# Gather products part by part over the groups of a half, and values turned with a group's 32 columns side by side

## The chip, the cores and the metric

One core of a Trainium2 chip runs the kernel. The metric is the device time of one execution in microseconds (us); less is better. The engines are TensorE (PE, with its weight loads shown apart as PEld), VectorE (DVE), ScalarE (ACT), GpSimd (POOL) and SyncE (SP), which issues most transfers. Each runs its own list of instructions in order and waits for the others on semaphores.

## The reference

Six residual blocks follow each other on a tensor of 2 x 512 tokens x 256: a feed-forward part F0, an attention A, F0 again, a feed-forward part F1, a state-space scan M, and F1 again. The change lies in the attention A:

```python
keys = jnp.einsum('bsd,hd->bhs', x, Wk)               # 128 heads
v = jnp.einsum('bsd,ed->bse', x, Wv).reshape(B, S, H, dv).transpose(0, 2, 1, 3)   # dv = 2
k_idx = jnp.argsort(keys, axis=-1)
v_sorted = jnp.take_along_axis(v, k_idx[..., None], axis=2)
top_vals = v_sorted[:, :, -k:, :]                     # k = 32
bot_vals = v_sorted[:, :, :k, :]
attn_top = jax.nn.softmax(q[..., None] * top_keys[:, :, None, :], axis=-1)
out_top = jnp.einsum('bhsk,bhkd->bhsd', attn_top, top_vals)
```

For each head the 32 largest and the 32 smallest keys are found, and the values (two numbers per position) at these 32 positions are fetched. This fetch is what the kernel calls the gather.

## The kernel before

**Order of work.** All engines walk one list, `SCHEDULE`, and each issues what is its own of every step. The attention has four rounds n = 0 to 3 (two batches times two sets of 64 heads, top and bottom halves on 128 partitions). Each round has the steps `keys` (DVE finds the 32 positions), `turn` (DVE turns the values), `hots` (DVE makes the one-hot rows), `lay` (ACT) and a transfer on SP that lays them into `OHB`, `cast` twice (ACT and POOL split the values in parts), `gather` twice (PE), `values` (DVE), and then `arg` (scores, PE, L1595), the exponentials (ACT, L933), `pv` (PE, L1607) and `ot` (PE, L1617). The rounds overlap: the gather of round n + 1 stands between the `arg` and `pv` steps of round n.

**The gather.** A position in 0..511 is split in a = position // 32 (16 values) and b = position % 32. The values of a head are f32; to be exact enough in bf16 they are split in three bf16 parts `V3[0..2]`, each 128 x 1024. ACT makes `V3[0]` out of `VB` (L1005, counts `vb_ready` up), POOL subtracts it from `VB` (L729), ACT makes `V3[1]` (L1005, `vb_ready` again), POOL makes `V3[2]` (L731, `v3_ready`). The 1024 columns are 2 numbers c x 16 values a for each of 32 groups g. `gather(n, i)` takes half i, 16 groups, into one PSUM bank: for each group three products, one per part, add into the same 32 columns of the bank. The stationary operand `ohb[:, gg]` is 128 x 128 bf16, whose columns lie 32 elements (64 bytes) apart in SBUF; it is loaded anew for every product. The moving operand is 128 x 32 bf16. So a half has 48 loads and 48 products, and the kernel has 8 halves, 384 of each. All of them have the line L1574.

In before the moving operand is `v3[k][:, :, :, gg]` of a tile with columns ordered (c a g): its 32 columns also lie 64 bytes apart. `turn_values` (L1260) writes `VB` in this order: two transposes of 32 x 32 blocks per round, 128x512 f32 each, whose writes run over neighbouring f32 addresses.

**What waits.** Before its first half a gather waits for the four transfers of `OHB` (`onehot_in`) and for all three parts (`v3_ready`). After each half DVE multiplies the bank with the mask of a (`pick_values`, L1271), sums (L1276) and copies into `VM` (L1286) in pairs of neighbouring elements, 32 elements from pair to pair; `pv` waits for the last copy. The next round's first `cast` waits until the last half is done, and the next `turn` waits for `v3_ready`.

Of the kernel before, what the change touches and what calls it, by code (L numbers as in the profile page):

```python
# [24 lines left out]
G32 = 32  # L25
# [324 lines left out]
def program(nc, x, cst, gu_idx, down_idx, lut, w_ug, w_dn, su_ug, su_dp, ws_ug, ws_dp,  # L350
# [7 lines left out]
    with ctx:  # L358
# [108 lines left out]
        VB = ht(0, 0, 2 * S)  # L467
# [4 lines left out]
        V3 = [part(S).bitcast(bf16) for _ in range(3)]  # L472
# [87 lines left out]
        vb_ready = sem("vb_ready")  # L560
        v_rest_ready = sem("v_rest_ready")
        v3_ready = sem("v3_ready")
# [521 lines left out]
        def _(dve):  # L1084
# [167 lines left out]
            def turn_values(n):  # L1252

                b, s = n // SETS, n % SETS
                if n:
                    dve.wait_ge(v3_ready, n)
                vb = VB.rearrange("p (c a g) -> p c a g", c=2, a=16)
                for c in range(2):
                    copied(dve, f"v{c}", b)
                    ins = nc.vector.transpose(vb[:, c, :, :], V[b][s][c].rearrange("p (a b) -> p a b", b=32))  # L1260
                ins.then_inc(v_turned, 1)
# [109 lines left out]
            v3 = DTV.rearrange("p (t h) -> p t h", t=T)  # L1371
# [37 lines left out]
            for kind, *at in SCHEDULE:  # L1409
# [30 lines left out]
                elif kind == "tap":  # L1440

                    b, c, back = at
                    if back == 1:
                        dve.wait_ge(conv_ready, CT * b + c + 1)
                    src = full(dve, "conv", b, c)
                    ins = nc.vector.scalar_tensor_tensor(  # L1446
                        XC[:, c, back:S], src[:, 0:S - back], CW[:, c, DCONV - 1 - back:DCONV - back],
                        XC[:, c, back:S], ALU.mult, ALU.add)
# [19 lines left out]
                elif kind == "coef":  # L1468

                    copied(dve, "G", at[0])  # L1470
                    for t in range(T):
                        ins = nc.vector.scalar_tensor_tensor(COEF[:, t * NH:(t + 1) * NH], v3[:, t, :], GCC[:, t:t + 1], SKIP[:, :],
                                                             ALU.mult, ALU.add)
# [14 lines left out]
        def _(pe):  # L1488
# [74 lines left out]
            def gather(n, i):  # L1563

                if i == 0:
                    pe.wait_ge(onehot_in, 64 * (n + 1))
                    pe.wait_ge(v3_ready, n + 1)
                v3 = [v.rearrange("p (c a g) -> p c a g", c=2, a=16) for v in V3]
                ohb = OHB.rearrange("p (k j g) -> p g (k j)", g=G32, k=4)
                dst = begin("gat", n, i)  # L1570
                for g in range(16):
                    gg = 16 * i + g
                    for k in range(3):
                        ins = nc.tensor.matmul(dst[:, g * 32:(g + 1) * 32], ohb[:, gg],  # L1574
                                               v3[k][:, :, :, gg], start=(k == 0), stop=(k == 2))
                done(ins, "gat", n, i)

            def reorder(n):
# [76 lines left out]
            for kind, *at in SCHEDULE:  # L1655
                if kind == "front":
                    front(*at)
                elif kind == "foldug":

                    i = at[0]  # L1660
                    c, n = i // 4, i % 4
                    if i == 0:
                        pe.wait_ge(wug_in, 32)
                    dst = begin("foldug", i)
                    for k in range(KD):
                        ins = nc.tensor.matmul(dst[:, :], NHAD if (c and k) else HAD, WUGRAW[k][:, n * 512:(n + 1) * 512],  # L1666
                                               start=(k == 0), stop=(k == KD - 1))
                    done(ins, "foldug", i)
                elif kind == "folddn":

                    i = at[0]
                    if i == 0:
                        pe.wait_ge(wdn_in, 32)
                    dst = begin("folddn", i)
                    done(nc.tensor.matmul(dst[:, :], HAD, WDN[:, 2 * i:2 * i + 2, :].rearrange("p m n -> p (m n)"),
                                          start=True, stop=True), "folddn", i)
# [18 lines left out]
                elif kind == "oT":  # L1695
                    b = at[0]
                    pe.wait_ge(oh_ready, SETS * (b + 1))
                    for k in range(2):
                        dst = begin("oT", b, k)
                        for t in range(T):  # L1700
                            ins = nc.tensor.transpose(dst[:, t * P:(t + 1) * P], OH[:, t * D + k * P:t * D + (k + 1) * P], IDENT)
                        done(ins, "oT", b, k)
                elif kind == "conv":
                    b, c = at
                    dst = begin("conv", b, c)
                    for k in range(KD):
                        ins = nc.tensor.matmul(dst[:, :], WIN[:, k, DI + c * P:DI + (c + 1) * P], XT[b][:, k, :],  # L1707
                                               start=(k == 0), stop=(k == KD - 1))
                    done(ins, "conv", b, c)
                elif kind == "dt":  # L1710
# [4 lines left out]
                    dst = begin("dt", b)  # L1715
                    for t in range(T):
                        for k in range(KD):
                            ins = nc.tensor.matmul(dst[:, t * NH:(t + 1) * NH], XT[b][:, k, t * P:(t + 1) * P],
                                                   WIN[:, k, DI + CONVC:DI + CONVC + NH], start=(k == 0), stop=(k == KD - 1))
                    done(ins, "dt", b)  # L1720
                elif kind == "z":
                    b, t = at
                    dst = begin("z", b, t)
                    for k in range(KD):
                        ins = nc.tensor.matmul(dst[:, :], XT[b][:, k, t * P:(t + 1) * P], WIN[:, k, 0:DI],  # L1725
                                               start=(k == 0), stop=(k == KD - 1))
                    done(ins, "z", b, t)
                elif kind == "G":
                    b = at[0]
                    pe.wait_ge(xc_ready, CT * (b + 1))  # L1730
                    dst = begin("G", b)
                    for t in range(T):
                        ts = slice(t * P, (t + 1) * P)
                        ins = nc.tensor.matmul(dst[:, ts], XC[:, 4, ts], XC[:, 5, ts], start=True, stop=True)
                    done(ins, "G", b)
                    dst = begin("BT", b)
                    for t in range(T):
                        ts = slice(t * P, (t + 1) * P)
                        ins = nc.tensor.transpose(dst[:, ts], XC[:, 4, ts], IDENT)
                    done(ins, "BT", b)  # L1740
                elif kind == "xt":
                    b, t = at
                    dst = begin("xt", b, t)
                    for c in range(4):
                        ins = nc.tensor.transpose(dst[:, c * P:(c + 1) * P], XC[:, c, t * P:(t + 1) * P], IDENT)
                    done(ins, "xt", b, t)
                elif kind == "cum":

                    b, i = at
# [3 lines left out]
                    dst = begin("cum", b, i)  # L1753
                    for j in range(2 * i, min(2 * i + 2, NCUM)):
                        col = C_CUM + j * P
                        ins = nc.tensor.matmul(dst[:, (j - 2 * i) * T * NH:(j - 2 * i + 1) * T * NH], CST[:, col:col + P], DTA,
                                               start=True, stop=True)
# [90 lines left out]
```

## Time and profile before

| | us |
|---|---|
| median of 3 runs | 633.53 (630.69 to 635.12) |
| profiled execution, its time | 629.77 |
| its span, first to last instruction | 628.0 |
| PE busy | 560.2 |
| DVE busy | 392.1 |
| ACT busy | 211.6 |
| POOL busy | 188.0 |
| L1574, the gather products, busy | 27.1, 384 of them |

The page has one row per engine with 40 equal slices of the span (15.7 us each, a digit is tenths), a row with TensorE's granted clock, the chain of work that ended last, and groups of instructions by line. The attention takes the slices from about 110 to 225 us. The profiled execution is 3.8 us below the median of the runs.

### The profile page before, as it was taken

Reading aid. Unit: us, or ns where it says so; the run is one execution under the profiler, and the core shown is the slowest. Engines: PE = TensorE matmul, PEld = TensorE weight load, DVE = VectorE, ACT = ScalarE, POOL = GpSimd, SP = SyncE. Lnnn points to the kernel's source line nnn. Section 1 sums busy time; section 2 is a strip of 40 time slices with the busy share of each in tenths; the row PEclk is TensorE's granted clock in tenths of the full one; section 3 lists DMA queues with packets and bytes.
Section 4 is the critical chain, followed back from the end, with each engine's and each line's share of the span. In section 5 each row is a group of like instructions: output and inputs, shape, how many; then the busy total and the mean of one; then the engine's idle time right before and its main releaser. Section 6 shows DMA issues by size and latency. Waiting matters only on the chain.

```text
span 628.0 us, 7000 instructions
## 1 busy us (share of the span) xinstructions
PE 560.2 (89%) x2476; PEld 359.7 (57%) x2476; DVE 392.1 (62%) x715; ACT 211.6 (34%) x365; POOL 188.0 (30%) x177
## 2 busy tenths in 40 slices
PE   0789899969999988999999999978866997999997
PEld 0334347526574544867788866744323644578886
DVE  7978995897894483345561385365897667553220
ACT  0332120666556457212461255401224511221220
POOL 1100004033126223307532064437360754710000
PEclk9999999977885689999999999998998998999999
DMA  8600100000000000000200000000000000000000
GB/s 325 215 0 1 50 1 1 1 18 18 1 18 18 1 1 2 0 2 0 89 0 1 2 1 1 0 0 1 1 0 1 1 2 0 1 1 1 33 2 33
DMA packets 7106, 13.18 MB, mean 21 GB/s; under 512 B 2032, under 2 KB 5152, under 8 KB 6560
## 3 DMA queue, kind: packets, MB, share of 16 engines
q1 hardware_dynamic: 4480, 7.43, 3.6%
q10 hardware_dynamic: 2592, 5.30, 2.3%
q8 instruction: 20, 0.33, 0.2%
q14 instruction: 14, 0.11, 0.1%
HBM read 10.64 MB, written 1.05 MB: 19 GB/s over the span
## 4 chain that ended last, share of the span: by engine, by line
PE 71%; DVE 16%; ACT 6%; issue 4%; POOL 2%; DMA 0%; DVEq 0%; SPq 0%; POOLq 0%; ACTq 0%
PE bank L1560 21%; PE bank L1649 19%; PE bank L1766 5%; PE bank L1574 4%; PE bank L1595 4%; PE bank L1707 2%; DVE U L1116 2%; PE bank L1725 2%; PE bank L1607 2%; PE bank L1516 2%; DVE U L1123 2%; DVE U L1446 1%; PE bank L1505 1%; PE bank L1666 1%; DVE XH L1156 1%
## 5 line engine op out<-in xcount | busy, mean ns | idle before, releaser
L780 POOL TENSOR_TENSOR U<-HT,U 128x512 f32<-128x512 f32 x54 | 59.5, 1124 | 76.1 <-DVE HT L1466 34.0
L1766 PE MATMUL bank<-U 128*128 128x512 f32 x96 | 49.9, 626 | 14.1 <-DVE bank L1379 6.3
L1649 PE MATMUL bank<-WDN,HT 128*128 128x256 f32 x256 | 56.6, 379 | 0.0
L1560 PE MATMUL bank<-XTH,WUGH 128*128 128x512 f32 x128 | 55.5, 434 | 0.0
L1311 DVE SCALAR_TENSOR_TENSOR HT<-bank,WSUG,SG 128x512 f32<-128x512 f32 x32 | 23.9, 751 | 48.4 <-PE bank L1560 39.7
L1649 PEld LDWEIGHTS bank<-WDN,HT 128*128 128x128 f32 x256 | 48.5, 190 | 7.9 <-issue 1.4
L1379 DVE TENSOR_TENSOR bank<-bank,U 128x512 f32<-128x512 f32 x54 | 37.6, 698 | 24.4 <-PE bank L1766 20.8
L1560 PE MATMUL bank<-XTL,WUGH 128*128 128x512 f32 x128 | 50.4, 394 | 0.0
L1560 PE MATMUL bank<-XTH,WUGL 128*128 128x512 f32 x128 | 50.3, 393 | 0.0
L794 POOL TENSOR_TENSOR RSTD<-VEPS,NHALF 128x4 f32<-128x4 f32 x12 | 14.0, 1166 | 111.5 <-DVE VEPS L1145 111.5
L1560 PE MATMUL bank<-XT,WGHOST 128*128 128x512 f32 (+1 forms) x96 | 43.0, 596 | 4.7 <-DVE WGHOST L1128 2.1
L922 ACT ACTIVATE SG<-bank,WSUG 128x512 f32<-128x512 f32 x32 | 22.0, 686 | 71.2 <-PE bank L1560 66.8
L1649 PE MATMUL bank<-WGHOST,HT 128*128 128x256 f32 (+1 forms) x192 | 44.6, 386 | 1.1 <-DVE HT L1307 1.1
L1649 PEld LDWEIGHTS bank<-WGHOST,HT 128*128 128x128 f32 (+1 forms) x192 | 35.2, 189 | 10.7 <-issue 6.3
L1766 PEld LDWEIGHTS bank<-U 128*128 128x128 f32 x96 | 17.6, 197 | 38.3 <-issue 30.9
L1201 DVE SCALAR_TENSOR_TENSOR X<-bank,X 128x512 f32<-128x512 f32 x20 | 13.8, 690 | 40.6 <-PE bank L1649 40.5
L1595 PE MATMUL bank<-U 32*128 32x512 f32 x128 | 31.6, 862 | 4.3 <-ACT U L902 3.3
L1307 DVE TENSOR_TENSOR HT<-bank,SG 128x512 f32<-128x512 f32 (+1 forms) x24 | 16.4, 687 | 29.6 <-PE bank L1560 23.5
L1560 PEld LDWEIGHTS bank<-XT,WGHOST 128*128 128x128 f32 (+1 forms) x96 | 16.7, 179 | 31.1 <-issue 25.7
L918 ACT ACTIVATE SG<-bank 128x512 f32<-128x512 f32 (+1 forms) x24 | 14.3, 598 | 57.3 <-PE bank L1560 53.6
L1505 PE MATMUL bank<-CST,XH 128*128 128x128 f32 x96 | 14.2, 296 | 21.2 <-DVE XH L1156 21.2
L1574 PEld LDWEIGHTS bank<-U 128*128 128x128 bf16 x384 | 26.4, 159 | 6.5 <-issue 6.5
(210 smaller groups left out, 1106.8 us busy)
## 6 DMA issues: line engine op xcount, KB each, us to landing
U<-in_w_ug ACTq DMA_DIRECT2D x2, 1024.0 KB, 11.2
U<-in_w_in SPq DMA_DIRECT2D x1, 1344.0 KB, 5.6
U<-in_gu_idx SPq DMA_DIRECT2D x1, 1120.0 KB, 8.8
X<-in_x SPq DMA_DIRECT2D x2, 512.0 KB, 10.5
WDN<-in_w_dn ACTq DMA_DIRECT2D x2, 512.0 KB, 13.9
U<-HT SPq DMA_DIRECT2D x16, 64.0 KB, 2.0
CST<-in_cst ACTq DMA_DIRECT2D x1, 892.0 KB, 11.2
U<-in_down_idx SPq DMA_DIRECT2D x1, 640.0 KB, 19.5
```

Source lines behind the costliest of these rows:

```text
L780: nc.gpsimd.tensor_tensor(W[n % WBUFS].rearrange("p (h c) -> p h c", c=HP), xd, ft.unsqueeze(2).to_broadcast([P, NH, HP]), ALU.mult).then_ ...
L918: ins = nc.scalar.activation(SG[u % 2][0:rows, :], src[0:rows, :], ACT.Silu)
L922: ins = nc.scalar.activation(SG[u % 2][:, :], src[:, :], ACT.Silu, scale=WSUG16[:, M1 + m:M1 + m + 1])
L1307: ins = nc.vector.tensor_tensor(HT[b][0:rows, m, :], src[0:rows, :], SG[u % 2][0:rows, :], ALU.mult)
L1311: ins = nc.vector.scalar_tensor_tensor(HT[b][:, m, :], src[:, :], WSUG16[:, m:m + 1], SG[u % 2][:, :], ALU.mult, ALU.mult)
L1379: nc.vector.tensor_tensor(heads(src[:, :]), heads(src[:, :]), spread(FQ, lv - 1, t), ALU.mult).then_inc(freed, 1)
L1505: ins = nc.tensor.transpose(dst[:, t * P:(t + 1) * P], XH[:, t, k * P:(k + 1) * P], IDENT)
L1560: ins = nc.tensor.matmul(dst[0:rows, :], w, xt, start=(t == 0), stop=(t == len(terms) - 1))
L1574: ins = nc.tensor.matmul(dst[:, g * 32:(g + 1) * 32], ohb[:, gg], v3[k][:, :, :, gg], start=(k == 0), stop=(k == 2))
L1595: done(nc.tensor.matmul(dst[:, :], AW[n % 2][heads, i * P:(i + 1) * P], QS[b][s][heads, :], start=True, stop=True), "arg", n, i, quad)
L1649: ins = nc.tensor.matmul(dst[:, i * D:(i + 1) * D], lhs(2 * j + i), rhs, start=(m == 0 and i == 0), stop=(m == last and i == 1), skip_grou ...
L1766: done(nc.tensor.matmul(dst[:, :], GM4[:, t, lv, :], W[n % WBUFS] if lv else XDT[b][:, t, :], start=(t == 0 and lv == LEVELS - 1), stop=Tr ...
```

## The change

The values are turned so that the tile's columns are ordered (g c a): the 32 columns of one group are neighbours. For this the two transposes of a round write with a step of 32 f32 elements (128 bytes) from one element to the next. The casts and subtractions run over whole tiles and stay as they are. In the gather the loop over the parts is now outside and that over the 16 groups inside, each part waits for itself alone, and the accumulation is marked as one over the whole bank: the first product of the bank starts it and the last one stops it. The number and shapes of products and loads stay.

```diff
@@ turn_values
-                vb = VB.rearrange("p (c a g) -> p c a g", c=2, a=16)
+                vb = VB.rearrange("p (g c a) -> p c a g", c=2, a=16)
                 for c in range(2):
                     copied(dve, f"v{c}", b)
                     ins = nc.vector.transpose(vb[:, c, :, :], V[b][s][c].rearrange("p (a b) -> p a b", b=32))
@@ gather
                 if i == 0:
                     pe.wait_ge(onehot_in, 64 * (n + 1))
-                    pe.wait_ge(v3_ready, n + 1)
-                v3 = [v.rearrange("p (c a g) -> p c a g", c=2, a=16) for v in V3]
+                v3 = [v.rearrange("p (g ca) -> p g ca", g=G32) for v in V3]
                 ohb = OHB.rearrange("p (k j g) -> p g (k j)", g=G32, k=4)
                 dst = begin("gat", n, i)
-                for g in range(16):
-                    gg = 16 * i + g
-                    for k in range(3):
-                        ins = nc.tensor.matmul(dst[:, g * 32:(g + 1) * 32], ohb[:, gg],
-                                               v3[k][:, :, :, gg], start=(k == 0), stop=(k == 2))
+                for k in range(3):
+                    if i == 0 and k < 2:
+                        pe.wait_ge(vb_ready, 2 * n + k + 1)
+                    elif i == 0:
+                        pe.wait_ge(v3_ready, n + 1)
+                    for g in range(16):
+                        gg = 16 * i + g
+                        ins = nc.tensor.matmul(dst[:, g * 32:(g + 1) * 32], ohb[:, gg], v3[k][:, gg, :],
+                                               start=(k == 0 and g == 0), stop=(k == 2 and g == 15), skip_group_check=True)
                 done(ins, "gat", n, i)
```

## Rows read from the trace of the kernel before

**Rows 1.** Page: TensorE's granted clock in 40 slices, in tenths of full speed.
```profile
PEclk9999999977885689999999999998998998999999
```

**Rows 2.** Page: the chain that ended last, shares of the span.
```profile
PE 71%; DVE 16%; ACT 6%; issue 4%; POOL 2%; DMA 0%; DVEq 0%; SPq 0%; POOLq 0%; ACTq 0%
PE bank L1560 21%; PE bank L1649 19%; PE bank L1766 5%; PE bank L1574 4%; PE bank L1595 4%; PE bank L1707 2%; DVE U L1116 2%; PE bank L1725 2%; PE bank L1607 2%; PE bank L1516 2%; DVE U L1123 2%; DVE U L1446 1%; PE bank L1505 1%; PE bank L1666 1%; DVE XH L1156 1%
```

**Rows 3.** Chain in order of time, 110 to 225 us: start, length, what.
```profile
142.19 6.14 PE bank L1574 x96
...
158.72 1.07 PE bank L1595 x8
159.78 1.00 PE bank L1607 x8
160.78 3.54 PE bank L1574 x48
...
166.39 2.89 PE bank L1574 x48
...
181.37 6.92 PE bank L1574 x96
188.29 2.02 PE bank L1595 x8
190.31 1.86 PE bank L1607 x8
...
197.40 3.55 PE bank L1574 x48
...
204.29 3.54 PE bank L1574 x48
```

**Rows 4.** Windows of L1574 alone: stretch, its length, PE busy (x), PEld busy (x), clock.
```profile
142.00:144.70 2.70, 2.70 (x48) 2.70 (x48) 0.97 0.00 0
...
166.60:169.00 2.40, 2.40 (x46) 2.40 (x45) 1.00 0.02 7
160.80:164.00 3.20, 3.20 (x46) 3.20 (x47) 1.00 0.00 0
197.40:200.60 3.20, 3.20 (x46) 3.20 (x47) 0.50 0.00 0
```

**Rows 5.** Windows of L1595 alone, same columns: its start, and eight at each clock.
```profile
158.60:158.67 0.07, 0.03 (x4) 0.03 (x4) 1.00 0.00 0
...
158.70:159.70 1.00, 1.00 (x8) 0.26 (x8) 1.00 0.00 0
...
200.90:202.90 2.00, 2.00 (x8) 0.49 (x8) 0.50 0.03 8
```

**Rows 6.** Windows of L1574 from 160.705 to 160.745, and on to 160.752 us.
```profile
160.71:160.75 0.04, 0.03 (x1) 0.04 (x1) 1.00 0.00 0
160.75:160.75 0.01, 0.01 (x1) 0.01 (x2) 1.00 0.00 0
```

**Rows 7.** Groups by line: busy us, mean ns of one, idle before.
```profile
L1005 ACT ACTIVATE U<-HT 128x1024 bf16<-128x1024 f32 x8 | 8.5, 1060 | 11.6 <-PE bank L1574 11.2 <-POOL HT L729 0.4
L994 ACT ACTIVATE HT<-HT 128x1024 bf16<-128x1024 bf16 x4 | 7.8, 1953 | 0.1
L1260 DVE STREAM_TRANSPOSE HT<-U 128x512 f32<-128x512 f32 x8 | 5.2, 691 | 0.1
```

**Rows 8.** DVE's short copies: one line's minimum, median, maximum; one instruction of 32 elements.
```profile
L1286 DVE COPY U<-U x32: 171/178/2133, 150.5 to 211.3; 32x32 f32<-32x32 f32 x32
...
141.42 0.17 DVE L1241 CAST U<-U 128x32 f32<-128x32 uint32 x1
```

**Rows 9.** Timeline around the gathers: start, length, what, idle before it.
```profile
145.01 0.71 DVE L1271 TENSOR_TENSOR HT<-bank,HT 128x256 f32<-128x256 f32 x2
148.37 0.76 DVE L1271 TENSOR_TENSOR HT<-bank,HT 128x256 f32<-128x256 f32 x2 [2.64 <-PE bank L1574]
...
194.92 2.13 POOL L731 TENSOR_TENSOR U<-HT,U 128x1024 bf16<-128x1024 f32 x1 [3.26 <-ACT U L1005]
```

**Rows 10.** Who waited for whom, 120 to 225 us: total us, times, longest.
```profile
PEld bank L1574 <- issue: 6.5, 7, 1.7
PEld bank L1607 <- DVE U L1286: 0.8, 1, 0.8
```

## The prediction

> **What bounds the kernel now.** I read the page's chain first, then the chain in order of time over the attention, then windows over L1574 alone, then the groups and timelines of the engines beside it. The page gives PE 71% of the chain that ended last, DVE 16%, and the gather's line L1574 4% [rows 2]. In order of time all gather halves lie on that chain: 6.14 + 3.54 + 2.89 + 6.92 + 3.55 + 3.54 = 26.58 us for 384 products, 69 ns each [rows 3]. Before and after each stand other PE pieces, and ACT's and DVE's waits in this stretch name PE. So a microsecond taken from a gather moves all that follows, up to the point where another engine is late. PE itself waits little at the gathers: its idle time before L1574 is 6.5 us over 7 places, all put down to "issue", none to POOL, the owner of the third part, nor to ACT [rows 10]. The new placement of the waits therefore removes nothing by itself, and the question is what sets the 69 ns.
>
> **Three things that it isn't.** The work of the array doesn't set it. Forty-six products take 3.20 us, 70 ns each, at granted clock 1.00, which is 2.4 GHz, and the same 3.20 us at 0.50, which is 1.2 GHz [rows 4]; the eight score products, which do follow the array, take 1.00 us at the one and 2.00 at the other [rows 5]. The rate at which PE can start instructions doesn't set it either: four loads and four products of L1595 start within 0.07 us, under 9 ns each [rows 5]. And the loads alone seem faster: the second load of a half starts 35 to 42 ns after the first, since one load lies in the window up to 160.745 and two in that up to 160.752 [rows 6]. What is left is the reading of operands from SBUF, and there the trace has a pair of rows. ACT copies 128x1024 bf16 with elements 64 bytes apart (L994) in 1953 ns, and the same count of neighbouring elements (L1005, f32 in) in 1060 ns [rows 7]: 893 / 1024 = 0.87 ns more for each element. The moving operand of the gather has just this spacing, 32 elements of 64 bytes: 32 x 0.87 = 28 ns per product, if PE pays what ACT pays. Two speeds exist at the same clock: 2.70 us for 48, which is 56 ns each (nearly all of the first half, and most of the half at 166), and 70 ns for the rest [rows 4]. I read the slower one as the two reads, both spaced, disturbing each other; the trace doesn't show that.
>
> **The change part by part.** *Moving columns side by side.* Bounds per product: 0 (PE doesn't pay for spacing, or something else holds the pace), and down to the load's own 38 ns, the middle of 35 to 42 [rows 6], at which all 384 take 14.6 us, 12 us less than now. I take ACT's price, because it is the one row with the same spacing and type: of 292 products at 70 ns 28 go, 8.2 us; the 92 at 56 ns can fall only to 38, 18 x 92 = 1.7 us. Sum -9.9 us.
>
> *Parts outside, groups inside.* The same 384 loads and products, and 4 more waits whose semaphores are up. As no wait for `v3_ready` shows before the gathers now [rows 10], I put this at nothing. It has one cover to keep: in round 3 POOL ends the third part at 197.05 [rows 9], and the gather starts at 197.40 in the chain [rows 3]. The chain of casts starts at the end of the last gather half, so it moves with it, and the two earlier parts have 32 products to run first. In before a PE that comes early would wait the whole time; after, only for the third part. Queued behind this wait on PE are the rest of the gather, then `arg` of the next step, for which ACT waits.
>
> *Transposes that write 128 bytes apart.* Eight of L1260, 691 ns each now [rows 7]. Bounds: nothing, from L1286, which writes in pairs 128 bytes apart and takes 178 ns for 32 elements where a plain L1241 takes 170 [rows 8]; and ACT's 0.87 x 512 = 0.45 us each, 3.6 us over all, from the other side. I take nothing: L1286 is the same engine and nearly the same write. The cover: in round 0 DVE waits 2.64 us for the second half [rows 9], and two rounds' transposes stand ahead of it, 4 x 0.45 = 1.8 us at the upper bound. With the gather as fast as forecast this cover shrinks by about 2.6 us, and then the 1.8 us would be paid in full. Behind DVE there are the copies L1286, and behind these `pv` on PE, which already waits 0.8 us once [rows 10]. What is late next when the first gathers are faster is thus DVE: its first multiplication starts at 145.01, right behind its own work, whenever PE is done [rows 9]. I take 0.7 us of the gain back for this.
>
> *Sum.* -9.9 + 0.7 = -9.2 us against the profiled execution: 629.77 - 9.2 = 620.6. That execution is 3.8 us below the median of the runs, so for the median 633.53 - 9.2 = 624.3 us, 1.5% faster.
>
> *What the skill says.* The Trainium skill (SBUF — State Buffer, "Door 1: The DMA port swizzle") has SBUF lines of 16 bytes, with full rate only if at least two accesses fall in a line. By this rule the moving reads gain as forecast, but the load, whose columns stay 64 bytes apart, and the transposes' writes could pay too; it gives no price. The Trainium skill (TensorE: Matmul & The Clock Gate, "LDWEIGHTS (loading the stationary operand)") speaks against the change: a load takes its columns / 1.2 ns, which for 128 is 107 ns whatever the moving operand, so the change would gain nothing and the time would stay 633.5. Rows 4 disagree with that figure, 56 and 70 ns for load and product together; the kind of rule, the load holding the pace, stays as the first rival.
>
> **The rivals.** *The load holds the pace.* If the stationary reads, spaced as before, are what takes the 56 ns of the undisturbed stretches, only the disturbance goes: 292 x (70 - 56) = 4.1 us, 629.4 us. For it: the smooth 56 ns at full clock [rows 4]. Against it: 35 to 42 ns from first load to second [rows 6]. *The layout changes nothing.* What keeps the 70 ns is in the hand-over from load to product or the supply of instructions, the same in both kernels: 633.5 us. For it: the pace is equal at both clocks [rows 4]. Against it: the quick starts of L1595 [rows 5]; these can have been ready ahead in a way that a long row of instructions isn't. *Slower: the clock.* TensorE's granted clock falls from 1.00 to about half several times between 142 and 235 us [rows 1]. If the new pace of the gathers or the moved waits let it fall over the stretch from 152 to 169 us too, which is at full clock now, each step's scores go from 1.07 to 2.02 us and its weighing from 1.00 to 1.86 [rows 3], 1.8 us a step. There are three steps in it, 5.4 us, and the f32 projections of about 1.8 us between them double as well: some 7 us, 640.5 us, if the gather itself gains nothing. It decides the sign where the gather gains less than 7 us, and makes the kernel over 1% slower where it gains less than 0.6 us. For it: the falls come at the gathers, whose products are short. Against it: the number of products stays and they come closer, not farther apart.
>
> **How the numbers follow.** Chances: forecast 0.42, the load holds the pace 0.20, nothing changes 0.27, slower by the clock 0.11. The predicted time is the forecast's, 624.3 us. The range goes from 619 (all 384 at 38 ns gives 633.5 - 12 = 621.5, and 2.5 us for the spread of the runs, 630.69 to 635.12) to 635.5, which holds the first two rivals with the same spread, and leaves out the clock's case and a tail of the others, about 2 in 10. The forecast's own range is 620 to 629. One percent, 6.3 us, is about what a measurement of this kernel can tell from no change. Faster by more, under 627.2: most of the forecast, 0.42 x 0.85 = 0.36, and 0.01 of the second case, together 0.37. Slower by more, over 639.9: half of the clock's case, 0.06. Within 1%: 0.57.
>
> **What would show it.** In the profile of the changed kernel: L1574's busy time falls from 27.1 us to about 17, a half of 48 from 3.5 to about 2.0 us; its pace stays equal at both clocks. If the load holds the pace, all halves take 2.7 us, smooth. If nothing changes, 3.5 us. L1260 stays at 0.69 us; at 1.14 the upper bound holds. `v3_ready` may appear as a wait of L1574 in round 3. The prediction is wrong if PE reads spaced bf16 as fast as neighbours, if L1260 goes above 1.35 us (2.64 / 4 more than now), or if the chain around 145 to 155 us goes over to DVE and takes more than 0.7 us back.

## The result and the profile after

| | before | after |
|---|---|---|
| median, us | 632.20 (9 runs, 630.45 to 635.12) | 629.09 (9 runs, 625.59 to 630.98) |
| ratio to before | | 0.9941, 95% interval 0.992 to 0.9962 |
| profiled execution, span, us | 628.0 | 628.6 |

The change makes the kernel 0.6% faster, 3.1 us between the medians, where 1.5% was forecast. A second series on another occasion, shown with the experiments, gave 0.992 (0.9896 to 0.9943). The direction was right, and the size was about a third of the forecast's 9.2 us.

The profiled execution of after is no faster than that of before, so the two have to be read stretch by stretch. The step after the attention, the statistics of the next block on POOL (L794), answers to one moment in both. The columns are start, length, what, and the idle time before it. First before:

```profile
235.16 1.02 POOL L794 TENSOR_TENSOR RSTD<-VEPS,NHALF 128x4 f32<-128x4 f32 x1 [11.40 <-DVE VEPS L1145]
...
512.82 1.01 POOL L794 TENSOR_TENSOR RSTD<-VEPS,NHALF 128x4 f32<-128x4 f32 x1
```

Then after:

```profile
233.28 1.02 POOL L794 TENSOR_TENSOR RSTD<-VEPS,NHALF 128x4 f32<-128x4 f32 x1 [9.80 <-DVE VEPS L1145]
...
513.44 1.01 POOL L794 TENSOR_TENSOR RSTD<-VEPS,NHALF 128x4 f32<-128x4 f32 x1
```

The attention ends 1.9 us earlier in after, and by 513 us this is lost. Little of the 1.9 us is the gather's. Where DVE's L1297 starts on both chains, at 215.47 us in before and 215.21 in after, after leads by 0.3 us. Most of the rest arises in two groups of products behind that, in the chain of before:

```profile
223.81 1.74 PE bank L1701 x8
225.55 2.02 PE bank L1595 x8
```

and in that of after:

```profile
223.53 1.09 PE bank L1704 x8
224.62 1.07 PE bank L1598 x8
```

They take 3.76 us in before, where the mean granted clock from 223.8 to 228.6 us was 0.64, and 2.16 us in after, where it was 1.00 from 223.5 to 226.7. So 1.6 us of this pair's 1.9 are the clock of these two executions.

Between 422 and 515 us no line of the program differs. From the L794 at the start of this stretch (422.19 us in before, 420.27 in after) to the next one it takes 90.6 us in before and 93.2 in after. What differs is the granted clock, 0.94 in before and 0.91 in after (mean over this window):

```profile
422.00:515.00 93.00, 73.67 (x229) 38.12 (x230) 68.23 (x116) 27.75 (x51) 48.88 (x45) 0.94 0.00 1
```

and the same window in after:

```profile
422.00:515.00 93.00, 76.51 (x227) 40.36 (x228) 65.88 (x113) 27.95 (x51) 46.46 (x44) 0.91 0.00 1
```

Such differences are found between executions of one and the same kernel too: the nine runs of after go from 625.59 us at a mean clock of 0.956 to 630.98 at 0.942. One profile therefore tells the times of instructions and the order of waits of that execution, and the series tell the time of the kernel.

The gather's products in windows of L1577 alone (the line of the products in after), answering to [rows 4]: stretch, length, PE busy (x), PEld busy (x), clock.

```profile
160.80:163.40 2.60, 2.60 (x44) 2.60 (x45) 1.00 0.00 0
198.00:200.60 2.60, 2.60 (x45) 2.60 (x45) 0.50 0.00 0
```

By this count, which takes in a few products begun before the window, one comes every 58 to 59 ns; from start to start it is 61 to 63 ns, at either clock, in all eight halves. Before has 71 to 72 from start to start in six halves, and 57 and 58 in two. The groups by line of after give the sums:

```profile
L1577 PE MATMUL bank<-U 128*128 128x32 bf16 x384 | 24.8, 215 | 0.0
L1260 DVE STREAM_TRANSPOSE HT<-U 128x512 f32<-128x512 f32 x8 | 8.2, 1100 | 0.1
```

The products are busy for 24.8 us instead of 27.1. The eight transposes take 1100 ns on average instead of the 691 of [rows 7]: seven take 1020 to 1097 ns and the last, in round 3, 1436. The page's chain has moved in part from PE to DVE, against [rows 2]:

```profile
PE 65%; DVE 21%; ACT 6%; issue 5%; POOL 2%; DMA 1%; DVEq 0%; SPq 0%; POOLq 0%; ACTq 0%
```

In order of time the chain of after runs over DVE from 158.80 to 190.01 us, where in before it ran over PE. The timeline of after shows where this ends, DVE first, then ACT and PE:

```profile
188.76 1.25 DVE L1250 STREAM_TRANSPOSE HT<-HT 128x1024 bf16<-128x1024 bf16 x1
...
187.71 1.06 ACT L1005 ACTIVATE U<-HT 128x1024 bf16<-128x1024 f32 x1 [5.36 <-PE bank L1577]
190.04 1.96 ACT L994 ACTIVATE HT<-HT 128x1024 bf16<-128x1024 bf16 x1 [1.27 <-DVE HT L1250]
191.90 2.03 ACT L933 ACTIVATE HT<-bank 128x512 f32<-128x512 f32 x4
...
192.53 3.53 PE L1598 MATMUL bank<-U 32*128 32x512 f32 x8 [1.03 <-ACT HT L933]
```

DVE's one-hots of round 3 end at 190.01; ACT has waited 1.27 us for them before it lays them (L994), the exponentials (L933) stand behind this on ACT, and PE waits 1.03 us for the exponentials. In before the same two ACT pieces stood so:

```profile
188.39 1.06 ACT L1005 ACTIVATE U<-HT 128x1024 bf16<-128x1024 f32 x1 [6.28 <-PE bank L1574]
189.49 1.97 ACT L994 ACTIVATE HT<-HT 128x1024 bf16<-128x1024 bf16 x1
```

and DVE's piece so:

```profile
188.21 1.25 DVE L1250 STREAM_TRANSPOSE HT<-HT 128x1024 bf16<-128x1024 bf16 x1
```

It ended at 189.46, and ACT began 0.03 us later. In the rounds before, where DVE had long been done, L994 began 0.10 us ahead of the end of L1005 (149.39 against 149.48, and 170.34 against 170.44 us); here it began 0.04 us behind it. So already in this execution of before DVE and PE arrived here together, and a quicker gather in rounds 1 and 2 had nothing to win beyond this point. The room differs from execution to execution: in the profiles of the two kernels below with the layout of before and turned loops, DVE ended 0.5 and 1.1 us before L994 began. The prediction read ACT's piece as PE-bound because ACT showed no wait for DVE.

### The profile page after: what moved, and what is told of

Its sections match the earlier page's. It is cut to its first block, busy times and chain, and to the rows that moved or that the text cites. A ratio compares the mean times of both kernels' runs of the same rounds, so it can differ in the third digit from the quotient of the medians.

```text
span 628.6 us, 7000 instructions
## 1 busy us (share of the span) xinstructions
PE 560.6 (89%) x2476; PEld 360.8 (57%) x2476; DVE 393.1 (63%) x715; ACT 211.6 (34%) x365; POOL 187.7 (30%) x177
## 4 chain that ended last, share of the span: by engine, by line
PE 65%; DVE 21%; ACT 6%; issue 5%; POOL 2%; DMA 1%; DVEq 0%; SPq 0%; POOLq 0%; ACTq 0%
PE bank L1560 21%; PE bank L1652 19%; PE bank L1769 5%; PE bank L1710 2%; DVE U L1116 2%; PE bank L1728 2%; PE bank L1516 2%; PE bank L1598 2%; PE bank L1577 2%; PE bank L1505 2%; DVE U L1123 2%; DVE U L1446 1%; PE bank L1669 1%; DVE XH L1156 1%; PE bank L1610 1%
## 5 line engine op out<-in xcount | busy, mean ns | idle before, releaser
L794 POOL TENSOR_TENSOR RSTD<-VEPS,NHALF 128x4 f32<-128x4 f32 x12 | 14.0, 1165 | 110.2 <-DVE VEPS L1145 110.2
L1560 PEld LDWEIGHTS bank<-XTH,WUGH 128*128 128x128 f32 x128 | 24.1, 188 | 7.7 <-issue 2.7
```

The costliest lines, as they stand in the source:

```text
L794: nc.gpsimd.tensor_tensor(RSTD[:, :], VEPS[:, :], NHALF[:, :], ALU.pow).then_inc(rstd_ready, 1)
L1560: ins = nc.tensor.matmul(dst[0:rows, :], w, xt, start=(t == 0), stop=(t == len(terms) - 1))
```

## The experiments

Two theories stood against each other after the result. The first: accesses 64 bytes apart are what is dear, for the load as well as for the product, and DVE, whose transposes now write spaced, stands close behind PE. The rivals: it is the order of the products that matters, or the supply of instructions.

### Layout alone, loops alone

The kernel before with the new layout but its own loops:

```diff
-                vb = VB.rearrange("p (c a g) -> p c a g", c=2, a=16)
+                vb = VB.rearrange("p (g c a) -> p c a g", c=2, a=16)
-                v3 = [v.rearrange("p (c a g) -> p c a g", c=2, a=16) for v in V3]
+                v3 = [v.rearrange("p (g ca) -> p g ca", g=G32) for v in V3]
-                                               v3[k][:, :, :, gg], start=(k == 0), stop=(k == 2))
+                                               v3[k][:, gg, :], start=(k == 0), stop=(k == 2))
```

> Only the layout is changed: values turned with a group's 32 columns side by side, the loops of the gather and its waits as before (three products after one another into the same 32 columns). Theory: the layout makes the whole difference in pace, so the gather's products come every 61 to 62 ns as in the changed kernel, its transposes take 1.1 us, and the time is that of the changed kernel, about 629 us, 0.4 to 0.8% under before. Rival: it is the order of the loops (no three products in a row into the same columns) that quickens the pace; then the pace here is 70 ns as before and the time is 632 to 634 us, 0 to 0.3% slower than before for the slower transposes.

Measured: 0.9939 (0.9917 to 0.996), products busy 24.7 us, transposes 1054 ns, 59 ns from start to start in the first half and 62 to 63 in the others. The layout gives the pace, all of it; the rival falls. The 0.61% are 3.9 us (2.5 to 5.3 by the interval), more than the 2.4 us that the products are busy for less, although the transposes take longer. Where the rest comes from isn't shown; the mean granted clock, whose median was 0.946 here and 0.941 in the runs of before beside it, may have a part in it.

The changed kernel with the old layout, that is the loops and waits alone:

```diff
-                vb = VB.rearrange("p (g c a) -> p c a g", c=2, a=16)
+                vb = VB.rearrange("p (c a g) -> p c a g", c=2, a=16)
-                v3 = [v.rearrange("p (g ca) -> p g ca", g=G32) for v in V3]
+                v3 = [v.rearrange("p (c a g) -> p c a g", c=2, a=16) for v in V3]
-                        ins = nc.tensor.matmul(dst[:, g * 32:(g + 1) * 32], ohb[:, gg], v3[k][:, gg, :],
+                        ins = nc.tensor.matmul(dst[:, g * 32:(g + 1) * 32], ohb[:, gg], v3[k][:, :, :, gg],
```

> Only the loops and the waits of the gather are changed: parts outside, groups inside, one accumulation over the bank; the layout as before. Theory: pace 70 ns (56 ns in places), transposes 0.69 us, time as before within 0.3%. Rival: the order of the loops gives the pace; then 61 to 62 ns here, and with the quick transposes a time below the changed kernel's, 627 to 629 us.

Measured: 0.9954 (0.9934 to 0.9974), products busy 28.0 us, transposes 691 ns. Neither expectation held as a whole: pace and transposes stayed as the theory has them, 69 to 71 ns from start to start, and still 0.46% was gained. The trace of this kernel has the reason in round 3, PE first and then POOL:

```profile
196.52 1.06 PE L1610 MATMUL bank<-HT,U 128*32 128x512 f32 x8
197.52 3.56 PE L1577 MATMUL bank<-U 128*128 128x32 bf16 x48
...
196.93 2.19 POOL L731 TENSOR_TENSOR U<-HT,U 128x1024 bf16<-128x1024 f32 x1 [3.09 <-ACT U L1005]
```

The gather starts at 197.52 while POOL still makes the third part, until 199.12. To test it, the wait was put back ahead of all three parts (the edit is shown against the kernel with the loops alone):

```diff
                     pe.wait_ge(onehot_in, 64 * (n + 1))
+                    pe.wait_ge(v3_ready, n + 1)
...
                 for k in range(3):
-                    if i == 0 and k < 2:
-                        pe.wait_ge(vb_ready, 2 * n + k + 1)
-                    elif i == 0:
-                        pe.wait_ge(v3_ready, n + 1)
```

> The kernel before with the loops of the gather turned (parts outside, groups inside, one accumulation over the bank), but with the wait for all three parts ahead of the first product as before. It differs from the run with the loops alone only in where the waits stand. Theory: what the loops alone gained, 0.46%, comes from the third part's wait in round 3, where two thirds of the half run while POOL still subtracts; so this kernel takes as long as before, 632 to 634 us, ratio 0.998 to 1.001, and its gather in round 3 starts after the end of L731. Rival: the order of the products itself gains, through the accumulation or the clock; then 630 us, as with the loops alone.

Measured: 1.0001 (0.9978 to 1.0025). By chance its profile has POOL's piece at the same moment:

```profile
196.52 1.07 PE L1607 MATMUL bank<-HT,U 128*32 128x512 f32 x8
199.16 3.54 PE L1574 MATMUL bank<-U 128*128 128x32 bf16 x48 [1.57 <-issue]
...
196.93 2.13 POOL L731 TENSOR_TENSOR U<-HT,U 128x1024 bf16<-128x1024 f32 x1 [3.10 <-ACT U L1005]
```

PE is done with its work at the same time, and now idles 1.57 us for the third part (the view calls it "issue", though the gather starts 0.10 us after the end of L731). The profile of the layout alone, whose wait also stands ahead of all parts, has the same 1.57 us there. So the waits by part are worth about what the loops alone gained, and the turned loops by themselves nothing that the interval can tell. In the profile of before this wait didn't show, because TensorE ran at its lower clock from 186.6 to 203.6 us and came to the gather 0.28 us after POOL had ended [rows 3, 9]; in the profiles of the three kernels in which it ran at the higher one before this gather (layout alone, loops alone, and this one), PE came first.

### The transposes

The changed kernel with transposes that write neighbouring addresses, and the kernel before with spaced ones. In both only the view in `turn_values` is exchanged, first in the changed kernel, then in the one before:

```diff
-                vb = VB.rearrange("p (g c a) -> p c a g", c=2, a=16)
+                vb = VB.rearrange("p (c a g) -> p c a g", c=2, a=16)
-                vb = VB.rearrange("p (c a g) -> p c a g", c=2, a=16)
+                vb = VB.rearrange("p (g c a) -> p c a g", c=2, a=16)
```

> The changed kernel, but the transposes write neighbouring addresses as before (the values come in the wrong order into the gather; all other work is the same). Theory: the spaced writes cost DVE 0.41 us in each of eight transposes, 3.3 us in all, and of these the ones of rounds 2 and 3 (and in part those of round 1) lie on the path, since DVE doesn't wait between 158 and 191 us; so this kernel is 1.5 to 2.5 us faster than the changed one, about 627 us, 0.8 to 1.0% under before, with transposes of 0.69 us. Rival: DVE has room for them, as the prediction had it; then the time equals the changed kernel's, 629 us, within 0.2%.

> The kernel before, but the transposes write 128 bytes apart as in the changed one (the values come in the wrong order into the gather; all other work is the same). Theory: transposes of 1.1 us on average, the gather's pace as before, and the time 1.5 to 2.5 us above before, 0.2 to 0.4% slower. Rival: DVE's waits cover it, 0 to 0.1% slower.

Measured: the changed kernel with quick transposes 0.9919 (0.9894 to 0.9944), which is 628.78 us, with transposes of 691 ns and the pace unchanged; the kernel before with spaced writes 0.9987 (0.9969 to 1.0005), with 1078 ns. That the spaced writes cost 0.36 to 0.41 us each is shown. That they cost the kernel anything at the gather's old or present pace isn't. The quick transposes are 0.3 us under the changed kernel of the first series and 0.8 us over that of the second, both less than the intervals can tell. The spaced writes in the kernel before cost at most 0.05%, so the expected 0.2 to 0.4% did not come. The rival, that DVE's waits cover them there, has the right time, and its profile speaks against it in round 3: L994 waited 0.54 us for DVE's one-hots, and PE 0.32 us for the exponentials behind it. Why the time doesn't show this stays open. In DVE's own row the cost is seen. From L1429, the first piece of the DVE stretch in the chain of after, to the end of the one-hots of round 3 DVE took 31.2 and 30.9 us in the two profiles of the changed kernel, and 30.3 with quick transposes. With a quicker gather the difference grows, below.

### What sets the pace

The stationary operand too is read 64 bytes apart. Two kernels read it from neighbouring columns, which leaves the one-hot values in the wrong places and the amount of work as it is (the line is the same in both):

```diff
-                ohb = OHB.rearrange("p (k j g) -> p g (k j)", g=G32, k=4)
+                ohb = OHB.rearrange("p (g kj) -> p g kj", g=G32)
```

> The kernel before, but the stationary operand of each product is read from neighbouring columns instead of columns 64 bytes apart (the one-hot values then stand in the wrong places; all work is the same). Theory (the load of 128 spaced columns sets a floor of 56.7 ns and its reads and the spaced moving reads disturb each other up to 70 ns): with a dense load the floor goes, and the pace is that of the spaced moving reads, 35 to 57 ns. Rival: the hand-over between load and product or the supply of instructions holds the pace; then 70 ns as before.

> The changed kernel with the stationary operand read from neighbouring columns too (one-hot values in the wrong places; all work is the same). Theory: both reads are dense, and the pace falls well under 56 ns, to 25 to 45 ns; eight halves take 10 to 17 us instead of 23.6. The time gains less than that, since DVE has no wait in rounds 1 and 2: 626 to 628 us. Rival: supply of instructions; 57 to 62 ns, as in the changed kernel.

Measured: before with dense loads 0.9909 (0.9875 to 0.9942), after with dense loads 0.9893 (0.9852 to 0.9934). The windows of the gather line alone, for before with dense loads at both clocks:

```profile
159.90:162.40 2.50, 2.50 (x46) 2.50 (x47) 1.00 0.00 0
195.70:198.20 2.50, 2.50 (x46) 2.50 (x47) 0.50 0.00 0
```

and for after with dense loads:

```profile
161.10:162.30 1.20, 1.20 (x48) 1.20 (x48) 1.00 0.00 0
199.00:200.20 1.20, 1.20 (x45) 1.20 (x46) 0.50 0.00 0
```

With both dense a product comes every 25 ns (27 in the one half at the lower clock), so the supply of instructions doesn't hold the 57 to 72 ns of the others; the last rival falls. The four cases together:

| | moving 64 bytes apart | moving dense |
|---|---|---|
| load 64 bytes apart | 69 to 72 ns, in places 57 | 62 ns |
| load dense | 57 ns, even | 25 ns |

One spaced read alone holds the pair at 57 ns (the moving one) or 62 (the load). That is 32 and 37 ns above 25; both together give 44 to 47 more and not 69, so the two overlap. Making only one of them dense takes away what they cost each other and not the floor. One thing doesn't fit: before, with both spaced, does two halves at 57 and 58 ns, and no half with only the load spaced is quicker than 59. What sets these halves apart isn't shown. The Trainium skill (SBUF — State Buffer, "Door 1: The DMA port swizzle") states a rule that fits, that an access which is alone in its 16-byte line pays; the traces agree for loads and products of TensorE (62 and 57 ns against 25), for ACT's reads (1953 against 1060 ns) [rows 7] and for DVE's writes (1054 to 1100 ns against 691).

By this rule, under which two accesses in a line are enough, a step of 8 bytes would be free for bf16, and a write of four f32 in a row too. The changed kernel with the values of four groups next to each other:

```diff
-                vb = VB.rearrange("p (g c a) -> p c a g", c=2, a=16)
+                vb = VB.rearrange("p (h c a l) -> p c a h l", c=2, a=16, l=4)
-                v3 = [v.rearrange("p (g ca) -> p g ca", g=G32) for v in V3]
+                v3 = [v.rearrange("p (h ca l) -> p h l ca", ca=32, l=4) for v in V3]
```

> The changed kernel with another order of the columns: the values of four groups lie next to each other (8 x 32 x 4), so that the transposes write runs of four f32 (16 bytes), and the 32 columns of a group are 8 bytes apart for the product. Theory (what costs is that each access falls in a 16-byte line of its own): transposes of 0.69 us as before and products every 61 to 62 ns as in the changed kernel, and a time like that of the changed kernel with quick transposes, 628 to 629 us, 0.7 to 0.9% under before. Rival 1: any spacing costs the product its full price; pace 70 ns, time 630 us, that of the loops alone. Rival 2: any break in the writes costs DVE in proportion; transposes between 0.8 and 1.1 us.

Measured: 0.9946 (0.9924 to 0.9969), transposes 690 ns, pace 62 to 64 ns. Both sizes came as the theory has them. The median, 628.87 us, lies in the expected 628 to 629, but 0.5% under before and not 0.7 to 0.9. The time lies with the changed kernel's and not clearly under it, which again leaves the transposes' share too small to see at this pace.

### Versions that beat both

The same trick for the loads makes them much cheaper with all work kept. One-hot columns and values both lie in runs of four groups; ACT lays the one-hot columns so, and the transfers write 256-byte pieces. Shown are the lines for the one-hot columns, those of SP first, then ACT's, then the view of the gather; the products index the new views, and the values change as above:

```diff
-            ohb = OHB.rearrange("p (k j g) -> p k (j g)", g=G32, k=4)
+            ohb = OHB.rearrange("p (h k jl) -> p k h jl", k=4, jl=128)
...
-                    sp.dma_start(ohb[heads, k, :], OHL[heads, :]).then_inc(onehot_in, 16)
+                    sp.dma_start(ohb[heads, k], OHL[heads, :].rearrange("p (h jl) -> p h jl", jl=128)).then_inc(onehot_in, 16)
...
-                    nc.scalar.activation(OHL.rearrange("p (j g) -> p j g", g=G32), OHT.rearrange("p (g j) -> p j g", g=G32),
+                    nc.scalar.activation(OHL.rearrange("p (h j l) -> p h l j", j=32, l=4), OHT.rearrange("p (h l j) -> p h l j", j=32, l=4),
...
-                ohb = OHB.rearrange("p (k j g) -> p g (k j)", g=G32, k=4)
+                ohb = OHB.rearrange("p (h kj l) -> p h l kj", kj=P, l=4)
```

> A version meant to be faster than both kernels, with all work kept: the values in runs of four groups (transposes write 16 bytes in a row), and the one-hot columns laid the same way, so that a load reads columns 8 bytes apart instead of 64; ACT's laying and the four transfers write this order (256-byte pieces instead of 2 KB). Theory (only an access that is alone in its 16-byte line is dear): transposes 0.69 us, products every 25 to 30 ns, eight halves 10 to 12 us instead of 24.8; time 624 to 627 us, 0.9 to 1.3% under before, near the run with dense loads and slow transposes (0.9893). Rival: a step of 8 bytes costs the load or the product as much as one of 64; pace 57 to 62 ns, time 628 to 630 us.

> As the version with runs for both operands, but the values side by side as in the changed kernel (slow transposes). Theory: pace 25 to 30 ns, transposes 1.05 to 1.1 us, time 1 to 2 us above the version with runs for both, because DVE doesn't wait in rounds 1 and 2. Rival: DVE's extra 0.4 us per transpose is covered: equal times within 0.2%.

> Values in runs of four; the one-hot columns fully side by side, laid by the transfers themselves in 64-byte pieces (4096 per round) straight from DVE's transpose, so that ACT's laying step (L994, 1.95 us, four times) is gone. Theory: the pace is 25 to 30 ns; the transfers take 6 to 12 us instead of 2, which is covered in rounds 1 and 2 (12 us from the one-hots to the gather) but not in round 3 (8 to 9 us), so the time is between 624 and 629 us. Rival: the transfers end early enough in every round; then ACT's 1.95 us in round 3 come back and it is the fastest, under 624 us.

> The changed kernel again, on the chip of the other three. Both theories: 0.992 to 0.996 of before, products every 61 to 62 ns, transposes 1.1 us.

| kernel | median, us | ratio to before | gather products busy, us |
|---|---|---|---|
| changed kernel, again | 627.96 | 0.992 (0.9896 to 0.9943) | 24.7 |
| runs of four for both | 623.28 | 0.985 (0.9821 to 0.9879) | 13.9 |
| runs for the loads, values side by side | 626.25 | 0.9888 (0.9856 to 0.992) | 13.9 |
| one-hots in 64-byte pieces | 623.45 | 0.9862 (0.9836 to 0.9888) | 13.3 |

The version with runs for both is 1.5% faster than before and 4.7 us under the changed kernel on the same chip; the two intervals don't meet. Its gather and transposes in the groups by line:

```profile
L1577 PE MATMUL bank<-U 128*128 128x32 bf16 x384 | 13.9, 191 | 0.0
L1577 PEld LDWEIGHTS bank<-U 128*128 128x128 bf16 x384 | 13.4, 118 | 6.8 <-issue 6.8
L1260 DVE STREAM_TRANSPOSE HT<-U 128x512 f32<-128x512 f32 x8 | 5.2, 691 | 0.1
```

The pace is 33 to 34 ns, not 25 to 30 as expected, and the time just under the expected 624 to 627 us: columns 8 bytes apart are much cheaper than 64 but not quite as cheap as neighbours. So two accesses in a line were not enough for the full rate here. Nor were they for ACT: its laying step, which now writes 8 bytes apart and reads neighbours, takes 2488 ns, against 1060 for L1005, which reads and writes neighbours (f32 in), and 1953 for the step as it was, reading 64 bytes apart and writing neighbours. Beside this version the one with spaced transposes is 3.0 us slower at the same pace, where 1 to 2 us were expected; this is near the 8 x 0.4 us that they take. The intervals overlap a little, so the time alone leaves it likely and not shown. The profiles point the same way: from L1429 to the end of the one-hots of round 3 DVE takes 29.2 us with quick transposes and 31.9 with spaced ones, and ACT waits 2.41 and 5.21 us for them. Eleven microseconds less of gather than in the changed kernel, and quick transposes, bring 4.7 in the time. The trace of the version with runs for both has ACT waiting for DVE in round 3:

```profile
185.61 1.06 ACT L1005 ACTIVATE U<-HT 128x1024 bf16<-128x1024 f32 x1 [2.67 <-PE bank L1577]
189.08 2.48 ACT L994 ACTIVATE HT<-HT 128x1024 bf16<-128x1024 bf16 x1 [2.41 <-DVE HT L1250]
```

The wait that the views don't list in before, and that is 1.27 and 0.75 us in the two profiles of the changed kernel, is 2.41 us here. With a quicker gather ACT, and PE behind it, wait longer for DVE's one-hots; with both reads dense and spaced transposes it is 6.4 us in round 3.

The version with 64-byte pieces drops ACT's laying step and has the loads fully dense, and its pace is 32 to 33 ns, with values 8 bytes apart. Its waits show what it pays:

```profile
PE bank L1569 <- DMA U<-HT: 8.9, 1, 8.9
```

PE stands 8.9 us before the gather of round 3, from 186.38 to 195.27 us. Not all of it is the transfers: DVE ends the one-hots only at 190.42, so 4.0 us are DVE's, and 4.9 pass from there to the gather. In the changed kernel the pieces of 2 KB take 2.0 us from issue to landing (median). The version is still as fast as the one with runs for both, so neither expectation held as a whole: the transfers weren't covered, and the median is 623.45, under 624. That the missing laying step makes up for the wait is likely and wasn't tested by itself. A version with the laying step gone and cheaper transfers wasn't tried.

## Why the prediction was right or wrong

**The chain and its reading.** Right that PE carries the chain over the gathers in before [rows 3], and wrong in taking from it that a microsecond saved there passes on. The step that failed is "ACT's and DVE's waits in this stretch name PE": L994 named nobody, with 0.03 us between DVE's end and its start. An engine that starts right when another ends can be waiting for it, also where no wait is listed; 0.10 us ahead of its own last piece's end against 0.04 behind it tells the two apart here. One row was also misread: the 6.5 us over 7 places of [rows 10], and the 0.8 us before `pv`, are idle time of the weight loads (PEld), and the gather's products sat idle 0.0 us. That nothing there names POOL or ACT is so.

**Three things that it isn't.** Right on the first two by the runs: not the array's clock, not the supply of instructions (25 ns with dense reads). Wrong on the third, that the loads seem faster: with only the load spaced the pair takes 62 ns. The 35 to 42 ns between the first two loads of [rows 6] don't hold for a long row of them; dense loads there stand 15 ns apart and then 25. The reading "two spaced reads disturb each other" agrees with the runs: 69 to 72 ns in most halves with both, 57 or 62 with one.

**Moving columns side by side.** The step that failed and that gave the size. ACT's 0.87 ns per element was taken off the whole of 70 ns, as if load and product stood one after the other; they overlap, and the load's own spaced read held the pace at 62. Forecast 8.2 + 1.7 = 9.9 us, measured 27.1 - 24.8 = 2.3 us of busy time. The first rival, "the load holds the pace", was right in mechanism and not in size: it forecast 56 ns in all halves and 4.1 us, and the halves run at 61 to 63. That the median, 629.09, lies next to its 629.4 is in part luck: the median of before has moved from 633.53 to 632.20 with more runs. The gain is 3.1 us, and 5.0 us in the second series, both more than the 2.3 us of busy time; what gives the rest isn't shown.

**Parts outside, groups inside.** Costed at nothing, and measured at 0.46% alone (0.26 to 0.66), from one wait in round 3. The step that failed is "no wait shows before the gathers now": the profile showed 0.28 us of room there by the timeline, in a stretch at the lower clock. The prediction itself named this place (with 0.35 us, by the chain), and put no price on it for executions at the higher clock. The gains of the layout (0.61%) and of the loops (0.46%) don't add up in the changed kernel (0.59 and 0.80%). In the profile of after POOL ends the third part at 197.57 and the gather starts at 197.86, and in the second profile of the same kernel at 198.13 and 198.15, so the waits by part had nothing to do in these executions. Whether that is the rule wasn't tested, and the intervals are too wide to say how much of either is lost.

**The transposes.** Taken at nothing because L1286 writes in pairs with little loss [rows 8]; measured at 0.36 to 0.41 us each, near the upper bound of 0.45 that came from ACT's read. L1286 was the wrong row to go by: it writes pairs of neighbours, and the transposes write single elements. The 0.7 us taken back had the right engine, and the wrong place: not the wait at 148 us, which shrank from 2.64 to 1.87 us, but the one-hots of round 3.

**The clock.** The case on the slower side didn't come: from 152.6 to 169.7 us the granted clock was 1.00 in after too. The mean granted clock goes roughly with the spread between the runs of one kernel. It is also higher in the quickest kernels, with medians of 0.953 (runs of four for both) and 0.955 (64-byte pieces) against 0.943 in the runs of before beside them. Whether the gather's pace moves the clock, or how much of the gains goes through it, no run separates.

**The range.** 619 to 635.5 held the time. The sign was right, and the size was about a third of the forecast's, for the two reasons above: the load's floor, and DVE close behind. The first is shown by the runs with dense loads, the second by the order of waits in the profiles; by how much each cut the gain isn't separated.

## What to carry to other kernels

Where two operands are read with a wide step, try making both dense, since here their reads overlapped and either one alone held the pace; runs of four groups gave DVE's writes all of it here (690 ns) and TensorE's reads most (33 to 34 ns against 25), and cost ACT's laying step 0.5 us each time. Before a saving on the critical chain is passed on to the end, look on every other engine for pieces that start within a few hundredths of a microsecond after another engine's end: they are the next bound, though no wait is listed. And a wait that is hidden by only a little room in a profile at the lower clock can be a real one in executions at the higher clock: 0.28 us of room there was 1.57 us of waiting here.

## What the runs showed of the hardware

- A bf16 load of 128 columns with a product of 32 columns takes 25 ns a pair with both reads dense, at either clock within 2 ns; 33 to 34 with loads 8 bytes apart, whether the moving columns are dense or 8 bytes apart; 32 to 33 with dense loads and moving columns 8 bytes apart; 57 when only the moving columns are 64 bytes apart, 62 when only the load's are, and 69 to 72 when both are, with single halves at 57, 58 and 64.
- A DVE transpose of 128x512 f32 takes 691 ns if it writes neighbours or runs of four, and 1053 to 1100 ns on average if each element goes 128 bytes further.
- An ACT copy of 128x1024 bf16 takes 1953 ns if it reads 64 bytes apart and writes neighbours, and 2488 ns if it reads neighbours and writes 8 bytes apart.
- The times of runs of one kernel go roughly with their mean granted clock: 625.59 us at 0.956 and 630.98 us at 0.942 for the changed kernel. The clock isn't all: two of its runs at 0.942 took 628.18 and 630.98 us.
